# Two graph layers and a hypergraph layer on 4096 nodes: the product of h with the first weights is made in the head and one layer ahead, and added on VectorE

## What was changed

`times_wa` now makes whole products of its own (start and stop set), at a block's place in the head for layer 1, and after chunk 5 of stages 1 to 8 for layer 2. ScalarE copies them out of PSUM: those of layer 1 stay in SBUF in `x_all`, those of layer 2 go through `y_old` to `y_mem` and come back in layer 2. VectorE adds them to the bank of the stage. `h_mem` and its traffic are gone. The four places of `raw_first` share their memory with `w_1`, `w_b`, `w_2` and `y_old`, and the order of the pairs' places is changed with the waits of their loads. The store of a made chunk of `inc` is issued before the load of the next chunk. The last block of the hypergraph layer has its x and its row of degrees in places of its own, so the result of block 6 is taken after pair 7 instead of pair 4.

```diff
         with ExitStack() as graph_only:
             w_1 = ...; w_b = ...; w_2 = ...
-            h_old = sb("h_old", [P, 2, BW], f32r, graph_only)
+            y_old = sb("y_old", [P, K, BW], f32, graph_only)
         with ExitStack() as made_only:
             made_1 = sb("made_1", [P, CW], f32, made_only)
+            sb("made_rest", [P, CW], f32, made_only)
             made_2 = sb("made_2", [P, CW], f32, made_only)
         raw_first = sb("raw_first", [P, 4, CW])
...
         def pair_at(i):
-            return (raw_first[:, 2:4, :], raw_first[:, 0:2, :], raw[:, 1:3, :], raw[:, 3:5, :],
+            return (raw_first[:, 0:2, :], raw[:, 1:3, :], raw[:, 3:5, :], raw_first[:, 2:4, :],
                     raw_last[:, 0:2, :], raw_last[:, 2:4, :])[i % PAIR_RING]
...
             def load(n):
...
-                if n < 2 * CHUNKS:
-                    load_chunk(n)
                 if is_made(old):
                     k = made_number(old // NC % NB, old % NC)
                     sp.dma_start(inc_mem[k, :, :], made_place[made_slot(k)]).then_inc(...)
+                if n < 2 * CHUNKS:
+                    load_chunk(n)

             def load_pair(i):
                 if i == 0:
-                    sp.wait_ge(h_used, 2 * NB * K)
-                elif i == 1:
-                    for place in (1, 2):
-                        sp.wait_ge(made_stored[place], 16 * place_uses(place))
-                elif i in (2, 3):
-                    sp.wait_ge(lo_ready, 2 * CHUNKS - RING + 2 * i - 2)
+                    sp.wait_ge(made_stored[1], 16 * place_uses(1))
+                elif i in (1, 2):
+                    sp.wait_ge(lo_ready, 2 * CHUNKS - RING + 2 * i)
+                elif i == 3:
+                    sp.wait_ge(made_stored[2], 16 * place_uses(2))
+                    sp.wait_ge(xblk_ready, NB)
...
             # ScalarE, head: after head_norm(b + 1)
+            def head_y(b):
+                act.wait_ge(y_done, b + 1)
+                nc.scalar.activation(y_first(b), main[:, 1, :, :], ACT.Copy).then_inc(y_ready, 1)
             # ScalarE, stages 1 to 8: TAKE after chunk 1, LEAVE_Y after chunk 8
                 if c == TAKE:
-                    act.wait_ge(chunk_done, q * NC)
+                    act.wait_ge(z_ready, q)
...
-                    nc.scalar.activation(h_new[:, HI, :, :], main[:, half, :, :], ACT.Relu).then_inc(h_hi_ready, 1)
+                    nc.scalar.activation(h_new[:, HI, :, :], y_first(b), ACT.Relu).then_inc(h_hi_ready, 1)
+                if c == LEAVE_Y:
...
+                    nc.scalar.activation(y_old[:, :, :], turned[:, :, :], ACT.Copy).then_inc(y_ready, 1)
...
             # VectorE, stages 1 to 8
                 if c == TAKE:
+                    dve.wait_ge(chunk_done, q * NC)
+                    dve.wait_ge(y_ready, q)
+                    nc.vector.tensor_tensor(y_first(b), main[:, half, :, :], y_first(b), ALU.add).then_inc(z_ready, 1)
+                if c == SPLIT_TAKEN:
                     dve.wait_ge(h_hi_ready, q + NB)
-                    lo_of(h_new[:, LO, :, :], main[:, half, :, :], h_new[:, HI, :, :],
-                          relu=True).then_inc(h_lo_ready, 1)
+                    lo_of(h_new[:, LO, :, :], y_first(b), h_new[:, HI, :, :], relu=True).then_inc(h_lo_ready, 1)
...
             def take_x(q):
+                b = q - NB - 1
                 dve.wait_ge(chunk_done, q * NC)
+                dve.wait_ge(y_loaded, 16 * (b + 1))
+                nc.vector.tensor_tensor(y_old[:, :, :], main[:, b % 2, :, :], y_old[:, :, :], ALU.add
+                                        ).then_inc(z_ready, 1)
+                dve.wait_ge(z_ready, q)
                 dve.wait_ge(xblk_loaded, (q - NB) * 16)
-                nc.vector.scalar_tensor_tensor(out=xblk[:, :, :], in0=main[:, (q - 1) % 2, :, :], scalar=0.0,
+                nc.vector.scalar_tensor_tensor(out=xblk[:, :, :], in0=y_old[:, :, :], scalar=0.0,
                                                in1=xblk[:, :, :], op0=ALU.max, op1=ALU.add).then_inc(xblk_ready, 1)
...
-                if b and j == FINISH:
+                if j == (NP - 1 if b == NB - 1 else FINISH) and b:
                     after_hyper(2 * NB + b)
...
             # TensorE
             def head_times(b):
                 pe.wait_ge(h_lo_ready, b + 1)
...
-                times_wb(made_of[b % 2], [...])
+                times_wb(made, head_h(b))
-            def times_wa(q, k):
-                pe.wait_ge(h_loaded, q * (16 * K) + 16 * (k + 1))
+            def times_wa(dest, h, place):
                 for f in range(K):
-                    ins = three(main[:, q % 2, f, :], weight, [h_old[:, s, :] for s in (HI, LO)], False, False)
-                ins.then_inc(h_used, 1)
+                    for k in range(K):
+                        ins = three(dest[:, f, :], [m[:, k, f * P:(f + 1) * P] for m in w_of[place]],
+                                    [part[:, k, :] for part in h], k == 0, k == K - 1)
+                ins.then_inc(y_done, 1)
...
             for b in range(NB):
                 head_turn(b)
+                head_times_wa(b - 1)
                 head_products(b - 2)
                 head_times(b)
+            head_times_wa(NB - 1)
```

More of the change, by code:

```diff
@@ L36 @@
 PLACES = 4
-WA_AT = (4, 9)
-TAKE, MAKE, SPLIT_MADE_HI, SPLIT_MADE = 1, 3, 6, 7
+TAKE, SPLIT_TAKEN, MAKE, SPLIT_MADE_HI, SPLIT_MADE = 1, 2, 3, 6, 7
+MAKE_Y, LEAVE_Y = 5, 8
 TURN, SUM, MEAN, SQUARE, VAR, ROOT, RSTD, NORM, SPLIT_NORM = 2, 5, 6, 8, 9, 10, 11, 12, 14
@@ L70, in late_at, with gnn_kernel @@
     return 5 + (45 * j) // PIECES
-def gnn_kernel(nc, adj_t, adj_rows, x_rows, x_cols, w, out, h_mem, x1_mem, rn_mem, rd_mem, inc_mem):
+def gnn_kernel(nc, adj_t, adj_rows, x_rows, x_cols, w, out, y_mem, x1_mem, rn_mem, rd_mem, inc_mem):
     f32, f32r = mybir.dt.float32, mybir.dt.float32r
@@ L157, in gnn_kernel @@
         made_place = [acc[:, :], made_1[:, :], made_2[:, :], made_3[:, :]]
-        rd_row = acc[:, 0:BW]
+        rd_row, rd_last = acc[:, 0:BW], acc[:, BW:CW]
+        x_last = made_3[:, :].rearrange("p (k n) -> p k n", k=K)
         rn_first = nat[:, :, :].rearrange("p t d -> p (t d)")[:, 0:BW]
@@ L185, in gnn_kernel @@
         h_lo_ready = sem("h_lo_ready")
-        h_stored = sem("h_stored")
-        h_loaded = sem("h_loaded")
-        h_used = sem("h_used")
+        y_done = sem("y_done")
+        y_ready = sem("y_ready")
+        y_stored = sem("y_stored")
+        y_loaded = sem("y_loaded")
+        z_ready = sem("z_ready")
         turned_done = sem("turned_done")
-        head_stored = [sem(f"head_stored{s}") for s in range(HEAD_RING)]
         made_done = sem("made_done")
@@ L223, in gnn_kernel @@
         rd_loaded = sem("rd_loaded")
+        last_loaded = sem("last_loaded")
         product = sem("product")
@@ L245, in head_part, with y_first @@
             return h_head[:, part, b % HEAD_RING, :]
+        def y_first(b):
+            return x_all[:, b, :, :].rearrange("p t d -> p (t d)").rearrange("p (k n) -> p k n", k=K)
         def tiles(b):
@@ L395, in load_late_rows @@
                              ).then_inc(late_full[j % LATE_RING], 16)
[L397 to L409, removed]
+            for n in range(RING, NC):
                 load(n)
@@ L426, in _ @@
                 sp.wait_ge(xblk_ready, 2 * NB + k)
-                sp.dma_start(out[NB - 1, :, k * BW:(k + 1) * BW], xblk[:, k, :]).then_inc(last_stored, 16)
+                sp.dma_start(out[NB - 1, :, k * BW:(k + 1) * BW], x_last[:, k, :]).then_inc(last_stored, 16)
             sp.wait_ge(last_stored, 16 * K)
@@ L439, in _, with store_y, load_y @@
             nc.gpsimd.memset(rn[:, :], 0.0).then_inc(const_step, 1)
[L441 to L453, removed]
+            def store_y(q):
+                pool.wait_ge(y_ready, NB + q)
+                pool.dma_start(y_mem[q - 1, :, :], y_old[:, :, :].rearrange("p k n -> p (k n)")
+                               ).then_inc(y_stored, 16)
+            def load_y(b):
+                pool.wait_ge(y_stored, 16 * NB)
+                if b:
+                    pool.wait_ge(xblk_ready, b)
+                pool.dma_start(y_old[:, :, :].rearrange("p k n -> p (k n)"), y_mem[b, :, :]).then_inc(y_loaded, 16)
             def load_xblk(source):
@@ L481, in spread_rn @@
                 if q == NB + 1:
-                    pool.wait_ge(h_stored, 16 * NB)
+                    pool.wait_ge(y_done, 2 * NB)
                     pool.wait_ge(made_done, 2 * NB)
@@ L489, in spread_rn @@
                                ).then_inc(rn_loaded[b % 2], 16)
[L491 to L496, removed]
             for q in range(1, NB):
-                store_h(q)
-                load_h(q, 1)
-                load_h(q + 1, 0)
+                store_y(q)
                 if q == 5:
@@ L504, in _ @@
             pool.dma_start(rn_first, rn_mem[0:1, :].partition_broadcast(P)).then_inc(rn_first_loaded, 16)
-            store_h(NB)
-            load_h(NB, 1)
             load_x_cols(0)
+            store_y(NB)
```

(118 more changed lines are left out.)

## The computation

```python
# x: 4096 x 256; adj: 4096 x 4096 (sparse values, diagonal set); W1, W2: 512 x 256
def gc_layer(h, W):                      # [h, adj @ h] @ W
    return concatenate([h, adj @ h], axis=1) @ W

h = maximum(layernorm(x), 0)
h = relu(gc_layer(h, W1)); h = relu(gc_layer(h, W2))
x = x + h

h = maximum(layernorm(x), 0)
head = (adj > 0).astype(float32)
head = head / maximum(sqrt(sum(head * head, axis=-1)), 1e-12)
inc = adj + head
x = x + (inc @ h) / sum(inc, axis=-1)
```

## Where the time went without the edit

| | |
|---|---|
| median of three runs | 1189.45 us |
| profiled execution | 1187.97 us, its span 1186.2 us |
| TensorE (PE) busy | 1159.5 us, 98% |
| VectorE (DVE) busy | 992.7 us, 84% |
| ScalarE (ACT) busy | 625.5 us, 53% |
| mean granted TensorE clock | 0.998 |
| DMA | 363.83 MB, 307 GB/s; one load of adj_t, 512 KB, issue to landing 5.9 us in the median |
| one chunk on TensorE, start to start, in layer 2 | 2.72 us |

### Profiler output for the unedited kernel

One profiled execution on the slowest core, in us unless ns is written; L12 is line 12 of the kernel. 1 busy time (PEld: TensorE's weight loads), 2 busy tenths in 40 slices (PEclk: granted clock), 3 DMA queues, 4 the chain that ended last, 5 costly groups with the idle time before them and its releaser, 6 DMA issues.

```text
span 1186.2 us, 14885 instructions
## 1 busy us (share of the span) xinstructions
PE 1159.5 (98%) x5349; PEld 966.2 (81%) x5349; DVE 992.7 (84%) x925; ACT 625.5 (53%) x828; POOL 59.8 (5%) x112
## 2 busy tenths in 40 slices
PE   4999999999999999999999999999899999999997
PEld 4888888888888888888888888887788888888886
DVE  7977878778887788888988888887998989889986
ACT  6555556555565553354454544544466666565331
POOL 1000000000000000000000000000000000000000
PEclk9999999999999999999999999999999999999999
DMA  9768888888898868898998999999899999998631
GB/s 355 255 243 311 310 312 314 313 318 298 308 325 310 314 228 301 309 320 302 317 336 301 315 336 313 320 298 368 316 381 359 364 379 360 351 393 300 220 133 62
DMA packets 102552, 363.83 MB, mean 307 GB/s; under 512 B 11280, under 2 KB 11856, under 8 KB 102480
## 3 DMA queue, kind: packets, MB, share of 16 engines
q1 hardware_dynamic: 88832, 314.09, 73.5%
q0 software_dynamic: 13648, 48.80, 11.8%
HBM read 305.14 MB, written 57.70 MB: 306 GB/s over the span
## 4 chain that ended last, share of the span: by engine, by line
PE 92%; DVE 4%; DMA 1%; issue 1%; ACT 1%; SPq 0%; DVEq 0%
PE main L1094 30%; PE main L1095 29%; PE main L1096 29%; PE made L1096 1%; PE made L1094 1%; PE made L1095 1%; DVE lo L755 1%; DVE lo_last L755 1%; DMA raw<-adj_t 1%; DVE stats L763 1%; PE made L1164 1%; DMA x_all<-x_rows 1%; ACT x_all L572 0%; PE turned L1111 0%; DVE acc L819 0%
## 5 line engine op out<-in xcount | busy, mean ns | idle before, releaser
L1096 PE MATMUL main<-lo,g_hi 128*128 128x512 f32 x1280 | 498.7, 390 | 0.0
L1094 PE MATMUL main<-hi,g_hi 128*128 128x512 f32 x1200 | 469.8, 392 | 1.2 <-DVE lo_last L755 1.2
L1095 PE MATMUL main<-hi,g_lo 128*128 128x512 f32 x1200 | 467.0, 389 | 0.0
L755 DVE TENSOR_TENSOR lo<-raw,hi 128x1024 fp32r<-128x1024 f32 x256 | 312.8, 1222 | 125.3 <-PE main L1096 121.8
L673 ACT ACTIVATE hi<-raw 128x1024 fp32r<-128x1024 f32 x256 | 270.3, 1059 | 278.6 <-PE main L1096 219.8
L1096 PEld LDWEIGHTS main<-lo,g_hi 128*128 128x128 f32 x1280 | 240.6, 188 | 50.6
L1094 PEld LDWEIGHTS main<-hi,g_hi 128*128 128x128 f32 x1200 | 225.3, 188 | 49.2 <-issue 2.5
L1095 PEld LDWEIGHTS main<-hi,g_lo 128*128 128x128 f32 x1200 | 225.4, 188 | 45.1
L819 DVE SCALAR_TENSOR_TENSOR acc<-raw,acc 128x1024 f32<-128x1024 f32 x120 | 146.0, 1217 | 0.7
L1094 PE MATMUL main<-hi_last,g_hi 128*128 128x512 f32 x336 | 131.8, 392 | 6.1 <-DVE lo_last L755 4.0
L1095 PE MATMUL main<-hi_last,g_lo 128*128 128x512 f32 x336 | 131.3, 391 | 0.0
(11 more groups left out here) (144 smaller groups left out, 1106.6 us busy)
## 6 DMA issues: line engine op xcount, KB each, us to landing
raw<-adj_t SPq DMA_DIRECT2D x280, 512.0 KB, 5.9
rows_late<-adj_rows SPq DMA_DIRECT2D x64, 512.0 KB, 8.0
inc_mem<-made SPq DMA_DIRECT2D x46, 512.0 KB, 6.6
h_old<-h_mem POOLq DMA_DIRECT2D x32, 512.0 KB, 6.9
nat<-adj_rows SPq DMA_DIRECT2D x32, 512.0 KB, 5.5
xblk<-adj_rows SPq DMA_DIRECT2D x32, 512.0 KB, 5.7
raw_first<-inc_mem SPq DMA_DIRECT2D x22, 512.0 KB, 6.1
raw_first<-adj_t SPq DMA_DIRECT2D x22, 512.0 KB, 6.0
```

What stands on the lines that cost most here:

```text
L755: return nc.vector.tensor_tensor(dest, value, high.bitcast(f32), ALU.subtract)
L1094: nc.tensor.matmul(dest, stationary[HI], moving[HI], start=start, stop=False)
L1095: nc.tensor.matmul(dest, stationary[LO], moving[HI], start=False, stop=False)
L1096: return nc.tensor.matmul(dest, stationary[HI], moving[LO], start=False, stop=stop)
```

## Expected

TensorE was taken to bound almost the whole kernel, with an unchanged product count. The terms -3 + 4 + 8 - 2.5 = +6.5 us on 1189.45 gave 1196 us, with 1188 to 1203 holding it 8 times in 10.

## Timing with the edit

The kernel now needs 2.6% more time.

The kernel with the change takes 1221.72 us (median of four, 1219.59 to 1223.52) against 1190.18 us before: ratio 1.0259, 95% interval 1.0242 to 1.0275. It is slower by 31.5 us where 6.5 were forecast. The profiled execution took 1221.91 us, its span is 1220.1 us.

What follows compares the result with a forecast made beforehand.

Steps and rivals of the forecast that it cites:

- Four terms: Whole kernel: products moved -3 us, VectorE's adds in layer 2 +4, hypergraph switch +8, end -2.5; sum +6.5 us.
- layer 2's: Graph layer 2, chunk 2: VectorE's further add makes the low part some 0.6 us late in seven stages, 4 us lost.
- The step that failed: VectorE gets a further add in every stage; a loss was counted only in graph layer 2, 4 us.
- The switch to the hypergraph layer: Pair 3's later load delays VectorE's step ahead of pair 1's low part; pair 1 starts near 838 us, 8 us lost.
- The head: Head and stage 0 grow by about 16 us from moved products, stages 9 to 15 lose 19: 3 us gained.
- The end: Before the last pairs: the two operations of block 6's result leave the chain, 2.5 us gained.
- The case that the prediction made for a faster kernel: Pair 3 lands within 3 us, VectorE's slack hides the adds: 2 us loss against 6.5 gain, 1185 us; faster 0.14.

## Afterwards

### Why the prediction was wrong

The direction was right (slower, 1196 us forecast), the size was not: 1221.7 us measured, outside the range up to 1203. Four terms were summed; three came out about as forecast, layer 2's came out larger, and the largest loss was in none of them.

**The step that failed: it put the price of VectorE's further add in every stage at the low part of chunk 2 in layer 2 alone, and at nothing in stages 1 to 8.** By the traces these stages lost about 20 us: 4.4 up to TensorE's count matmuls of stage 1, 15.7 from there to those of stage 8. That is two thirds of the whole, and it is the main cause of the measured outcome. The prediction followed the add on VectorE, and did not ask who waits for its result. ScalarE's relu of the finished block used to wait for TensorE only; with the change it waits for VectorE's add, and in ScalarE's list it stands ahead of the high part of chunk 2, for which TensorE comes next. In stage 3 ScalarE stood 4.34 us, and TensorE 1.86 us. The Trainium skill, "PSUM — Partial Sum Buffer", section "Engine vs sequencer instructions", calls the queues of ScalarE and VectorE strict FIFO; this trace agrees, as the high part at 223.05 us had nothing left to wait for but its place. A row sum between the relu and the high part adds its 1.03 us where there is one: in stages 4 and 6 there is none, and TensorE stood for 0.83 us.

The matmul gaps in stages 1 to 8 (0.98 to 2.02 us each above the usual 0.23) sum to 14 us; two stretches at half clock behind them cost some 1.5 us each (7 or 8 matmuls 0.43 us apart instead of 0.23). The rest is some 0.3 us a stage, which stays with the repaired order and was not looked into, and about 1 us of a first wait in the head that happened to be longer in this execution (3.50 against 2.54 us). With nothing but the relu moved behind the high part of chunk 2, the kernel took 1206.0 us, so 15.7 us came back, and stages 1 to 8 were 2 us longer in all than before the change, where they had been 16 us longer.

**The switch to the hypergraph layer, forecast at 8 us, was right.** The step: pair 3's load, now behind the taking of x, holds a VectorE operation ahead of pair 1's low part. TensorE's last matmul of pair 0 starts 25.9 us later than before the change, its first of pair 1 34.2 us later: 8.3 us lost between them. The load took 7.1 us from issue to landing, inside the 6 to 8 of the forecast. With pair 3 loaded early and pair 2 late, 7.7 us came back. Not in the sum was that TensorE would return at half clock after 10 us of idleness (granted 0.50 from 863 to 868 us). That costs little on balance, as the kernel before had a stretch at half clock too, from 851.1 us on: from pair 1 to the end both take about as long, 355.8 and 356.1 us.

**The head, forecast at 16 us longer, was right:** up to the count matmuls of stage 1 the kernel with the relu moved, which has no stall in stage 1, takes 16.4 us more than the kernel before (120.20 against 103.76). The first product filled most of TensorE's longest wait for a low part of h there (2.8 us), as told, and the others went in at 2.72 us each without a stall of their own.

**Layer 2, forecast at 4 us lost for VectorE's further add, lost more:** from the turn of x in stage 9 to the one in stage 15, six stages gave back 9.4 us of the 16.3 that left them, so they lost 6.9. The forecast had 0.6 us a stage; the gaps in front of chunk 2 were 0.8 to 1.2 us above the usual one in these six, 5.4 us together. The mechanism was the forecast one as far as the trace goes: with VectorE's second operation taken behind that low part, the stalls at chunk 2 vanished. But only 3.3 us came back by the medians, and other stalls appeared behind late loads. That the loads have less time, with 2.72 us less of matmuls in a stage of 47.2 us, is argued and not shown.

**The end, forecast at 2.5 us gained, was right** by the trace: the wait of 2.26 us (a gap of 2.65) before the last pairs is gone. It was not tried alone.

The case that the prediction made for a faster kernel is added up wrongly: its gains, 3 us from moving the products and 2.5 at the end, make 5.5 and not 6.5, which gives 1186 and not 1185 us. Its conditions did not hold either: the load took 7.1 us and not 3, and the adds were not hidden.

So moving the products could gain about 3 us in any case (19 us out of seven stages, 16 into the head), and each of three lists that were not adjusted to it cost more: ScalarE's in stages 1 to 8, the order of the loads at the switch, VectorE's in layer 2. With the first two reordered the kernel took 1197.2 us. That this is near the 1196 of the forecast is chance, as the 8 us at the switch are in the forecast and mostly gone from that kernel. With all three reordered it is still 0.29% slower than before (1193.86 us). The store ahead of the load was without effect in the kernel with the whole change: with the load first it took 1221.48 us.

Layer 2 still loses time in that last kernel (six stages gave back 8.9 of 16.3 us in its trace); how this divides between VectorE's operations, the stores ahead of the loads and the transfers is open.

### What to carry to other kernels

When a sum moves to another engine, look up each reader of the result and what stands behind that reader in its engine's list. The extra operation may be free where it executes and stall another engine where it is awaited, and what stands between the reader and the operation that is really urgent adds its own time; here moving one ScalarE operation by one chunk gave back 15.7 of 31.5 us. When a buffer's place decides when a load can be issued, give the late place to the tile that is needed last, and see whose operation, in which list, waits for it first.

### What the runs showed of the hardware

Equal stalls of TensorE did not cost the same. In the kernel with the change, five stalls of 1.86 us in front of chunk 2 in layer 1 look alike in the rows; after those that ended at 120.19 and 225.56 us the granted clock fell to half for some 3 us, after those at 173.56, 329.90 and 433.00 us it did not. The Trainium skill, "TensorE: Matmul & The Clock Gate", section "What's actually happening", lists an idle state at 1.2 GHz and a busy one at 2.4 GHz; the matmul spacing of 0.43 and 0.23 us in these stretches agrees.

Two more kernels kept these five stalls: the one with the load ahead of the store fell to half clock behind one of them (stage 3), the one with pair 3 early behind two (stages 2 and 7). The three kernels with the relu moved had no such stall, and none of them fell in layer 1. So the lower clock came here after stalls of under 2 us with closely spaced matmuls before and after, 5 times in 15, and which stall it followed changed from one trace to the next.
